# A third width class for the dense experts of a routed MoE layer, with its own list and loop

### What is the reference?

```
topk_idx, topk_w = _route(x, gate_weight, e_bias)     # 8 of 64 experts per token
# each expert keeps its first CAP = 256 tokens, in token order
h  = silu(xe @ w1.T) * (xe @ w3.T)                     # width 128
ye = h @ w2.T
out = sum over kept (token, expert) of weight * ye
shared = silu(x @ shared_gate.T) * (x @ shared_up.T) @ shared_down.T
return out + shared                                    # + residual h outside
```

### What does the change do?

- A **third class**, *middle*: over 128 tokens, kept tokens not all in the first 384 but in the first 512. It computes columns in parts of 384 and 128 (`PARTS_M`) and the last down group has one tile (`YG_M`). Its list has 40 places; `active`, `onehot`, `lists`, the sums and the tables grow to fit. Lists are now 208 numbers, before 168.
- **Loops.** Short, full, middle. The first pair (x = 2, 3) is full, the last pair middle. Of the full pairs all but one (at least one) are in the loop, of the middle pairs likewise. Where the sparse groups need more passes, these go to the short loop, no longer to the full one.
- **Counts.** Four integers. TensorE, SyncE and ScalarE read them together; GpSimd reads only the one that it uses. VectorE reads each one just ahead of its loop: the first ahead of the second `hidden` of x = 3, the next two ahead of the full and middle loops, the last behind the loops.
- **Behind the loops.** A middle expert doesn't touch tile 4, so its `acc` sums are added earlier or between groups, and SyncE stores tile 4 first.

```
-NDF, NDS, NS1 = 40, 40, 88
+NDF, NDM, NDS, NS1 = 40, 40, 40, 88
+MIDDLE = 512
+PARTS_M = ((0, FIRST), (FIRST, MIDDLE - FIRST))
+YG_M = [(0, 1), (2,), (3,)]
+def loop_end(eng, at):
+    return eng.value_load(lists[0:1, at:at + 1], min_val=1, max_val=LOOPS_MAX)
 def loop_ends(eng):
-    return [eng.value_load(...) for at in (LA_AT, LB_AT, LF_AT)]
+    return [loop_end(eng, at) for at in (LA_AT, LB_AT, LC_AT, LM_AT)]
 def store_rows(eng, t, both):
+    if t == NTILE - 1:
+        eng.wait_ge(acc_added, 5)
+    else:
+        eng.wait_ge(y1_taken, both * 6 + (18 + (1, 1, 2, 3)[t]))
...
 # SyncE
-with sp.Fori(short, both) as i:
+with sp.Fori(short, wide) as i:
     load_experts(i, lambda i, s: (i - short) * 2 + (FE + 2 + s), True)
-load_experts(both, lambda i, s: full * 2 + (FE + 2 + s), False)
+with sp.Fori(wide, both) as i:
+    load_experts(i, lambda i, s: (i - wide) * 2 + (ME + s), True)
+load_experts(both, lambda i, s: mids * 2 + (ME + s), False)
-for t in (0, 2, 4):
+for t in (4, 0, 2):
...
 # VectorE, lists
-step(nc.vector.tensor_tensor(dense[:, 1:2], of_early, kept[:, :], ALU.is_ge))
+step(nc.vector.tensor_scalar(dense[:, 1:3], of_early, kept[:, 0:1], None, ALU.is_ge))
+step(nc.vector.scalar_tensor_tensor(active[:, 1:2], dense[:, 2:3], dense[:, 1:2], dense[:, 0:1], ALU.subtract, ALU.mult))
-for k, n in enumerate((NDS, NDF, NS1)):
+for k, n in enumerate((NDS, NDM, NDF, NS1)):       # onehot; the sums likewise
-step(nc.vector.tensor_scalar(sums_f[:, 3:4], sums_f[:, 1:2], -2.0, 1.0, ALU.add, ALU.max))
-link(nc.vector.tensor_scalar(loops_f[:, 0:1], sums_f[:, 0:1], 1.0, None, ALU.max))
-link(nc.vector.tensor_tensor(loops_f[:, 1:2], loops_f[:, 0:1], sums_f[:, 3:4], ALU.add))
-link(nc.vector.tensor_tensor(loops_f[:, 1:2], loops_f[:, 1:2], sums_f[:, 2:3], ALU.max))
-link(nc.vector.tensor_tensor(loops_f[:, 2:3], loops_f[:, 1:2], loops_f[:, 0:1], ALU.subtract))
+link(nc.vector.tensor_scalar(sums_f[:, 4:6], sums_f[:, 1:3], -1.0, 1.0, ALU.add, ALU.max))
+step(nc.vector.tensor_copy(loops_f[:, 3:4], sums_f[:, 4:5]))
+step(nc.vector.tensor_scalar(loops_f[:, 0:1], sums_f[:, 0:1], 1.0, None, ALU.max))
+link(nc.vector.tensor_tensor(sums_f[:, 1:2], sums_f[:, 4:5], sums_f[:, 5:6], ALU.add))
+link(nc.vector.tensor_tensor(sums_f[:, 3:4], sums_f[:, 3:4], sums_f[:, 1:2], ALU.subtract))
+link(nc.vector.tensor_tensor(loops_f[:, 0:1], loops_f[:, 0:1], sums_f[:, 3:4], ALU.max))
+step(nc.vector.tensor_tensor(loops_f[:, 1:2], loops_f[:, 0:1], sums_f[:, 5:6], ALU.add))
+link(nc.vector.tensor_tensor(loops_f[:, 2:3], loops_f[:, 0:1], sums_f[:, 1:2], ALU.add))
...
 # VectorE, ahead of and between the loops
 add_output(2, before_it, (1, 2))
+short = loop_end(dve, LA_AT)
 hidden(3, 1, (1,))
 add_output(3, it, (0,))
-short, both, full = loop_ends(dve)
...
+wide = loop_end(dve, LB_AT)
+with dve.Fori(short, wide) as i:
+    wide_pair(i, lambda s: gate_of_full(i - short, s), PARTS1, YG)
+both = loop_end(dve, LC_AT)
+with dve.Fori(wide, both) as i:
+    wide_pair(i, lambda s: gate_of_middle(i - wide, s), PARTS_M, YG_M)
...
 # VectorE, behind the loops
+mids = loop_end(dve, LM_AT)
-its = [gate_of_full(full, s) for s in range(2)]
+its = [gate_of_middle(mids, s) for s in range(2)]
 dve.wait_ge(acc_in[0], 32)
 add_items(0, 0, 2)
+add_items_of_last(0)
 hidden(x + 1, 1, (0,))
-add_output(x, its[0], (1, 2))
-hidden(x + 1, 1, (1,))
+add_output(x, its[0], (1, 2), groups=YG_M)
+hidden(x + 1, 1, (1,), PARTS_M)
 add_items(0, 2, 4)
-add_items_of_last(0)
 dve.wait_ge(acc_in[1], 32)
 add_items(1, 0, 4)
+add_output(x + 1, its[1], (0,), last=True)
 add_items_of_last(1)
-add_output(x + 1, its[1], last=True)
+add_output(x + 1, its[1], (1, 2), last=True, groups=YG_M)
```

More of the change, by code:

```diff
@@ L277, in vit_tower @@
         kept = sb("kept", [NR1, 1])
-        dense = sb("dense", [NR1, 2])
-        active = sb("active", [NR1, 3])
-        rank_n = sb("rank_n", [NR1, 3])
+        dense = sb("dense", [NR1, 3])
+        active = sb("active", [NR1, 4])
+        rank_n = sb("rank_n", [NR1, 4])
         onehot = sb("onehot", [NR1, NLIST])
-        sums_f = sb("sums_f", [1, 4])
-        loops_f = sb("loops_f", [1, 3])
+        sums_f = sb("sums_f", [1, 6])
+        loops_f = sb("loops_f", [1, 4])
         counts = sb("counts", [1, 2])
-        lists = sb("lists", [1, LF_AT + 1], mybir.dt.int32)
+        lists = sb("lists", [1, LM_AT + 1], mybir.dt.int32)
         patch_in = [sem(f"patch_in{k}") for k in range(KP)]
@@ L519, in _ @@
             sp.wait_ge(lists_ready, 1)
-            short, both, full = loop_ends(sp)
+            short, wide, both, mids = loop_ends(sp)
             sp.wait_ge(choice_ready, 2)
@@ L882, in _ @@
             act.wait_ge(lists_ready, 1)
-            short, both, full = loop_ends(act)
+            short, wide, both, mids = loop_ends(act)
             def finish_items(hh):
@@ L901, in _, with wide_pair @@
                     finish_items(hh)
-            with act.Fori(short, both) as i:
+            def wide_pair(i, parts):
                 for s in range(2):
@@ L906, in _ @@
                     keep_items(hh, 0)
-                    silu_of(i * 2 + (4 + s), (1,))
+                    silu_of(i * 2 + (4 + s), (1,), parts)
                     keep_items(hh, 1)
                     finish_items(hh)
+            with act.Fori(short, wide) as i:
+                wide_pair(i, PARTS1)
+            with act.Fori(wide, both) as i:
+                wide_pair(i, PARTS_M)
             for s in range(2):
-                silu_of(both * 2 + (4 + s))
+                silu_of(both * 2 + (4 + s), (0, 1), PARTS_M)
             for t in (1, 3):
@@ L1353, in _, with hidden @@
             layernorm(3, lambda: scanned_stats(NTILE - 1))
-            def hidden(x, slot, halves=(0, 1)):
+            def hidden(x, slot, halves=(0, 1), parts=PARTS1):
                 for n in halves:
-                    c0, width = PARTS1[n]
+                    c0, width = parts[n]
                     dve.wait_ge(silu_ready, x * 2 + (n + 1))
@@ L1366, in hidden_first, with add_output @@
                                         ALU.mult).then_inc(hT_ready, 2)
-            def add_output(x, gate, grps=(0, 1, 2), first=False, last=False):
+            def add_output(x, gate, grps=(0, 1, 2), first=False, last=False, groups=YG):
                 for grp in grps:
-                    tiles = YG[grp]
+                    tiles = groups[grp]
                     dve.wait_ge(y1_mm, x * 3 + (grp + 1))
@@ L1541, in gate_of_full, with gate_of_middle, wide_pair @@
                 return gate_of(bass.ds(n * 2 + (FCOL + 2 + s), 1))
-            with dve.Fori(short, both) as i:
+            def gate_of_middle(n, s):
+                return gate_of(bass.ds(n * 2 + (MCOL + s), 1))
+            def wide_pair(i, gate_of_pair, parts, groups):
                 for s in range(2):
@@ L2038, in expert_up_part, with expert_up, expert_down @@
                     last.then_inc(gu_mm, done)
-            def expert_up(s, halves=(0, 1)):
+            def expert_up(s, halves=(0, 1), parts=PARTS1):
                 for n in halves:
                     for j in range(2):
-                        expert_up_part(s, n, j)
-            def expert_down(s, x, grps=(0, 1, 2), first=False, last=False):
+                        expert_up_part(s, n, j, parts=parts)
+            def expert_down(s, x, grps=(0, 1, 2), first=False, last=False, groups=YG):
                 for grp in grps:
-                    tiles = YG[grp]
+                    tiles = groups[grp]
                     pe.wait_ge(hT_ready, x * 2 + (2 if grp == 2 or first else 1))
@@ L2096, in _ @@
             expert_down(1, 1)
-            short, both, full = loop_ends(pe)
+            short, wide, both, mids = loop_ends(pe)
             def transpose_rows(hh, s, q):
@@ L2161, in _, with wide_pair @@
                     expert_down(s, x, (1,), True)
-            with pe.Fori(short, both) as i:
+            def wide_pair(i, parts, groups):
                 for s in range(2):
@@ L2177, in _ @@
                     pe.wait_ge(idx_ready, hh + 2)
-                    expert_down(s, x, (1, 2))
+                    expert_down(s, x, (1, 2), groups=groups)
+            with pe.Fori(short, wide) as i:
+                wide_pair(i, PARTS1, YG)
+            with pe.Fori(wide, both) as i:
+                wide_pair(i, PARTS_M, YG_M)
             for s in range(2):
@@ L2188, in _ @@
             pe.wait_ge(ysp_ready, both * 4 + 2)
-            expert_down(1, both * 2 + 5, (1, 2), last=True)
+            expert_down(1, both * 2 + 5, (1, 2), last=True, groups=YG_M)
 def shape_constants():
@@ L2219, in shape_constants @@
     tokens[:, :NTILE, 2] = 1
-    early = (np.arange(NPAD) < FIRST).astype(f).reshape(NTILE, P).T
+    early, middle = ((np.arange(NPAD) < n).astype(f).reshape(NTILE, P).T for n in (FIRST, MIDDLE))
     return dict(validb=valid.astype(bf), upto=np.triu(np.ones((NR1, NR1), f)),
-                early_b=np.stack([valid, early], 2).astype(bf),
```

(1 more changed line is left out.)

62 lines of the change are left out of this document (31 added, 31 removed).

### Where does the old version spend its time?

The page is one execution under the profiler, slowest core; times in us unless marked ns, Lnnn a source line. Parts: engine busy times, 40 slices in busy tenths (PEclk is TensorE's granted clock), DMA queues, the critical chain, the costliest instruction groups (busy, mean ns, idle before and its releaser), DMA issues. The chain is left out here.

```text
span 424.4 us, 8289 instructions
## 1 busy us (share of the span) xinstructions
PE 399.4 (94%) x2738; PEld 308.1 (73%) x2746; DVE 251.9 (59%) x635; ACT 139.5 (33%) x351; POOL 158.5 (37%) x130
## 2 busy tenths in 40 slices
PE   8999999978998799999999999899989999999993
PEld 6675657765777699999987657556656686788872
DVE  0548968776670102211148689998878665665636
ACT  1050067786321011122202695553601123322220
POOL 2007844441034500100165059993000166755530
PEclk9999999999899889999999999999999999999998
DMA  8864078001058666788135034330104768987463
GB/s 253 251 167 151 2 246 301 2 3 59 1 183 301 204 212 239 250 291 283 54 92 192 21 119 114 114 116 0 58 2 117 247 175 217 243 186 189 95 145 97
DMA packets 33085, 63.58 MB, mean 150 GB/s; under 512 B 6206, under 2 KB 20973, under 8 KB 30749
## 3 DMA queue, kind: packets, MB, share of 16 engines
q1 hardware_dynamic: 27485, 51.88, 38.6%
q0 software_dynamic: 5280, 11.03, 10.4%
q10 hardware_dynamic: 288, 0.26, 0.2%
HBM read 50.53 MB, written 12.63 MB: 149 GB/s over the span
## 5 line engine op out<-in xcount | busy, mean ns | idle before, releaser
L2035 PE MATMUL PS<-xT,w1s 128*128 128x384 f32 (+1 forms) x192 | 54.9, 427 | 0.0
L1244 DVE COPY scratch<-PS 128x144 f32<-128x144 f32 (+1 forms) x16 | 5.0, 319 | 67.6 <-PE PS L1877 54.5
L2035 PEld LDWEIGHTS PS<-xT,w1s 128*128 128x128 f32 x192 | 34.6, 190 | 11.9 <-issue 0.2
L1325 DVE TENSOR_TENSOR_SCAN scratch<-scratch,PS 128x592 f32<-128x592 f32 x32 | 41.5, 1360 | 1.4 <-PE PS L1967 1.4
L651 POOL DMA_INDIRECT scratch<-xg,idx_nxt x18 | 18.0, 998 | 63.7 <-DVE idx_nxt L1490 39.5
L1868 PE MATMUL PS<-scratch,w0up 128*128 128x144 f32 (+1 forms) x256 | 38.4, 311 | 1.3 <-DVE scratch L1227 1.0
L1868 PEld LDWEIGHTS PS<-scratch,w0up 128*128 128x128 f32 x256 | 36.7, 199 | 3.2 <-DVE scratch L1227 2.1
L1947 PE MATMUL PS<-scratch,ident 128*128 128x384 f32 (+1 forms) x136 | 37.6, 421 | 0.0
L801 ACT ACTIVATE scratch<-PS 128x288 f32<-128x288 f32 (+1 forms) x32 | 13.8, 431 | 69.9 <-PE PS L1868 68.3
L1877 PE MATMUL PS<-scratch,w0dn 128*128 128x144 f32 (+1 forms) x256 | 35.2, 296 | 0.0
L1877 PEld LDWEIGHTS PS<-scratch,w0dn 128*128 128x128 f32 x256 | 34.4, 190 | 0.0
(11 more groups left out here) (336 smaller groups left out, 753.7 us busy)
## 6 DMA issues: line engine op xcount, KB each, us to landing
w0dn<-in_w0dn SPq DMA_DIRECT2D x9, 1024.0 KB, 5.2
w0up<-in_w0up SPq DMA_DIRECT2D x9, 1024.0 KB, 6.3
w0dn<-in_w SPq DMA_DIRECT2D x16, 384.0 KB
scratch<-rows_c SPq DMA_DIRECT2D x14, 296.0 KB, 3.2
by_expert<-zeros SPq DMA_DIRECT2D x2, 1920.0 KB, 11.1
w1s<-in_w SPq DMA_DIRECT2D x14, 256.0 KB
w1s<-in_w SPq DMA_DIRECT2D x14, 128.0 KB
w0up<-in_patchesT SPq DMA_DIRECT2D x6, 296.0 KB, 4.1
```

The lines of the kernel that those rows point to most:

```text
L1325: nc.vector.tensor_tensor_scan(hs[:, n % STATES, c, :], barA[:, k % BA, :], IB[n % 2], 0.0, ALU.mult, ALU.add).then_inc(scanned, 1)
L2035: last = mm(PS[:, (2 * n if bank is None else bank) + j, 0:width], w1s[:, s, w:w + F1], xT[:, c, c0:c0 + width], start=c == 0, stop=c == 1)
```

### What were the times without the change?

| | |
|---|---|
| median of 3 runs | 423.07 us (420.5 to 425.69) |
| profiled execution | 426.24 us |
| its span (first to last instruction) | 424.4 us |
| TensorE busy | 399.4 us, 94% |
| VectorE busy | 251.9 us, 59% |
| ScalarE, GpSimd busy | 139.5 and 158.5 us |
| DMA queues for instructions | 32 packets, 0.4 MB |
| MoE1 | from about 304 us to the end |
| short loop (2 passes), full loop (2 passes) | 334.3 to 366.3, 366.3 to 405.1 us |

### Faster or slower?

Faster: a run takes 0.59% less time than it did.

The changed kernel takes **420.94 us** (median of 20 runs, 418.37 to 423.32) against 423.61 us (20 runs, 419.79 to 425.69): a ratio of **0.9941, 95% interval [0.9921, 0.9961]**, 2.5 us faster, give or take 0.85. The forecast was 421.0 (from a median of 423.07) and -2.1 us.

A forecast was written before the change was run, and what follows sets the result against it. TensorE was taken to bound the loops, VectorE's lists and the `acc` scatter, copy and adds the rest. Terms +0.6 +0.45 -0.96 -1.41 -0.8 = -2.1 us, from the median of 423.07 to 421.0; range 417.5 to 425.5.

The forecast's parts named there:

- The routing, +0.6: Ahead of the loops, longer lists and more counts on VectorE, straight on TensorE's wait before the running-count products: +0.6 us.
- TensorE's fourth read, +0.45: Fourth loop count loaded on TensorE's queue ahead of the next expert's matmul: +0.45 us, taken between nothing and 0.65.
- VectorE's reads, -0.96: Before the first loop, spreading VectorE's count loads brings the comparison 1.3 us sooner; TensorE's waits of 0.41 and 0.55 vanish.
- The narrow loop, -1.41: Chain to the scatter into `acc` behind the loop starts sooner by one middle expert and one up part: 0.94 + 0.47.
- The price of a middle expert: TensorE's gain per middle expert: 0.47 us in the second up part, 0.47 in the last down group, together 0.94.
- the forecast of nothing, at most 0.3: VectorE's count loads at the full and middle loops' edges: covered by slack at the first; nothing, at most 0.3, at the second.
- The tail, -0.8: VectorE's adds and SyncE's stores behind the copy of `acc`: some 0.4 us sooner, plus 0.41 from the first expert.
- The store order: SyncE's stores at the end go from tiles 0, 2, 4 to 4, 0, 2; last issue ends at 1.97, before 2.40.
- The two middle experts of the last pair save TensorE another 1.9, I give this nothing: Behind the loops, TensorE's 1.9 us saving counts nothing because VectorE is waiting for the copy of `acc` then.
- My rival of 419.4: All TensorE's saving counts, four experts giving 3.76 us instead of 2.2, if the `acc` copy doesn't end the wait; chance 0.10.
- the gathers: Rival: the narrower loop waits for gathered rows, 0.68 us in each of two halves, about 422.4 us; chance 0.17.
- The cold third loop: Rival: instruction fetches stall engines at the third loop's edges, +2.3 us for one, +6.7 for two (425.4 to 429.8); chance 0.10.

### Why was the prediction right?

**The routing, +0.6, was right** (+0.62): the costs of ops in a chain where each waits for the last came out of the rows of before as they were.

The measured 420.94 lies 0.06 us from the forecast of 421.0. That close a hit is luck: the forecast started from a median of 423.07 where 20 runs gave 423.61, and its step of -2.1 was smaller than the -2.4 of the stages and the -2.5 of the ratio. The terms stand on their own, each against a stage and a kernel with that edit taken back.

**TensorE's fourth read, +0.45, was too small**: it cost 0.63 (2.72 to 3.35), and 0.64 came back without it. I had taken 0.2 of cover from matmuls still running. There was none, it pushed the third expert back by its whole length. The row of 0.23 "issue" ahead of the weight load already said so: the queue that reads the counts also issues the weight loads, and it had run out of them; that gap is 0.92 now. The Trainium skill (Runtime: NRT & Kernel Launch, Instruction fetch mechanics) states some 200 ns for a register. These loads, from a tile in SBUF, took 0.30, and the step from one count to the next 0.65, so the figure doesn't fit them.

**VectorE's reads, -0.96, were right**: -1.13 in the changed kernel, -0.97 alone. That the two waits are replaced by at most 0.2 of new ones holds in both.

**The narrow loop, -1.41, was right**: -1.38, and 1.38 comes back with a full-width loop. The price of a middle expert (0.94) was a little high: two halves took 17.69 us, 0.82 less each than full ones. At the edges the forecast of nothing, at most 0.3, held. At the first, VectorE's 0.63 more of issue time (1.35 against 0.72) was out of TensorE's sight. At the second it seems to have cost about 0.1: the first middle half took 8.81 us, and 8.72 in the kernel whose reads all stand ahead of the loops. In two other profiled executions, where the second comparison came late for TensorE, that half took 8.98 and 9.04.

**The tail, -0.8, was right in size**: -1.0 by the stages, and 1.0 comes back with the full last pair. The store order that I counted as a part of the sum isn't one; VectorE's two adds fewer, 0.82 of the 0.87, are what is left; both kernels have the fifth tile's add of `acc` on the way to the last add, so moving it between the groups isn't seen to win anything.

**"The two middle experts of the last pair save TensorE another 1.9, I give this nothing"** held, but for half a reason. The wait for `acc` hides it, and without that wait it would still be only 1.0, since the narrower matmuls uncover other work. My rival of 419.4 priced this as pure TensorE time and was wrong by that.

**Of the rivals**, the gathers cost as before (0.63 in the short loop, none in the middle one). The cold third loop didn't come: TensorE was busy for all of the loop's one pass (8.81 and 8.88 us), with one instruction packet more in each of the two queues of the page (19 and 15, before 18 and 14). The Trainium skill (Runtime: NRT & Kernel Launch, Instruction fetch mechanics) has a fetch stall for a taken branch whose target lies outside the pages held. No trace here shows such a stall, and none shows whether these branches leave those pages. A fifth pass didn't come either.

The range of 417.5 to 425.5 was made of the spread of runs and one late fetch; all 20 runs lie in it. The prediction's sentence that changes of under 2% can hardly be told from none holds for three runs that spread by 5 us. With 20 runs of each kernel a change of 0.6% stood clear of its interval.

### What carries over to other kernels?

A saving inside a loop that one engine fills is worth nearly its full time (0.82 of 0.94 us here); behind the loop ask which chain it starts sooner, and whether the work taken away was also the cover for something else. A read of a register that nobody needs yet is a wait for everything queued behind it: 0.6 us in this kernel, on whichever engine the next matmul depends on. It belongs where that engine waits anyway, or nowhere if the count isn't used; moved to the edge of a loop that TensorE fills, it still cost 0.2 to 0.4. To measure a change of half a per cent late in a program, time the stages from a mark just ahead of it; here the whole times of kernels whose stages differ by 1.0 and 1.4 us could not be told apart. And before a difference between two executions is called an effect, look at all the others that have the same stage: the clock behind the pause looked settled by two of them and wasn't.

### What did the runs show of the hardware?

The granted clock fell from 1.00 to 0.50 within the eight matmuls behind a pause of 1.89, 1.95 and 2.34 us, and not behind 1.76, 1.79, 2.09 and 2.15 us, in one profiled execution each of seven kernels; what tells them apart isn't known. It did not fall behind the 0.95 us of the kernel before, whose ten records took 2.42. The read of a count on TensorE's queue cost 0.63 us ahead of the third expert, where its weight loads had run out, and 0.43 and 0.24 us at the edges of two loops, with matmuls still running ahead of it (0.45 and 0.21 in a second kernel).
